# A two-layer transformer kernel: maxima split on VectorE, layer-1 stores and the last groups moved, and 209 TensorE passes that nobody reads

**Trace summary.** The page is one execution under the profiler, slowest core; times in us unless marked ns, Lnnn a source line. Parts: engine busy times, 40 slices in busy tenths (PEclk is TensorE's granted clock), DMA queues, the critical chain, the costliest instruction groups (busy, mean ns, idle before and its releaser), DMA issues.

```text
span 1314.4 us, 19946 instructions
## 1 busy us (share of the span) xinstructions
PE 1231.9 (94%) x6720; PEld 687.2 (52%) x6720; DVE 900.3 (68%) x1324; ACT 673.5 (51%) x1401; POOL 471.1 (36%) x738
## 2 busy tenths in 40 slices
PE   6899999999999999998999989999899999999957
PEld 5555555554545454544545545455455555555536
DVE  5766757577877678766887849878666686676323
ACT  3255656555655556555564435444445646545513
POOL 1242613024422433225213355443463443353430
PEclk9899999998999999998999969799796998987978
DMA  7746655675425733365335553344742553442220
GB/s 221 233 138 186 171 167 151 190 215 146 107 64 163 222 78 94 101 175 156 91 76 148 148 161 86 105 123 138 195 113 53 125 137 68 116 123 57 82 75 32
DMA packets 136592, 171.91 MB, mean 131 GB/s; under 512 B 31124, under 2 KB 61460, under 8 KB 136492
## 3 DMA queue, kind: packets, MB, share of 16 engines
q1 hardware_dynamic: 136492, 170.64, 47.3%
HBM read 92.94 MB, written 76.55 MB: 129 GB/s over the span
## 4 chain that ended last, share of the span: by engine, by line
PE 76%; DVE 6%; issue 5%; DMA 5%; POOL 4%; ACT 2%; SPq 2%; POOLq 0%; DVEq 0%; ACTq 0%
PE st L1141 14%; PE o L1158 13%; PE d L77 9%; PE s L1128 8%; PE d L78 8%; PE d L79 7%; PE s L1168 2%; DMA tmp<-recs_dram 2%; DVE row_max L852 2%; PE d L1232 1%; PE s L1232 1%; PE s L77 1%; PE d L1190 1%; PE s L1233 1%; PE d L1233 1%
## 5 line engine op out<-in xcount | busy, mean ns | idle before, releaser
L1019 ACT ACTIVATE probs<-st 128x512 f32<-128x512 f32 (+3 forms) x1024 | 479.3, 518 | 421.2 <-PE st L1141 418.6
L852 DVE TENSOR_REDUCE row_max<-s 128x2 f32<-128x1024 f32 (+3 forms) x512 | 518.6, 1019 | 64.9 <-PE s L1128 55.4
L1141 PE MATMUL st<-q_rows,k_rows 50*128 50x512 f32 (+3 forms) x1024 | 366.9, 429 | 17.5 <-ACT probs L1019 9.5
L1128 PE MATMUL s<-k_rows,q_rows 48*128 48x512 f32 (+3 forms) x1024 | 362.0, 433 | 11.8 <-ACT max_rows L1002 2.0
L1141 PEld LDWEIGHTS st<-q_rows,k_rows 50*128 50x128 f32 x1024 | 168.5, 194 | 300.6 <-ACT probs L1019 184.9
L1158 PE MATMUL o<-probs,v_all 128*17 128x512 f32 (+3 forms) x2048 | 239.8, 542 | 5.1 <-POOL probs L788 4.9
L850 DVE TENSOR_TENSOR s<-s,const 128x256 f32<-128x256 f32 x256 | 109.4, 427 | 132.6 <-PE s L1128 131.0
L1128 PEld LDWEIGHTS s<-k_rows,q_rows 48*128 48x128 f32 x1024 | 164.2, 194 | 44.6 <-issue 37.8
L77 PE MATMUL d<-w_hi,xT_hi 128*128 128x512 f32 x260 | 115.3, 443 | 9.3 <-POOL xT_lo L748 7.7
L787 POOL TENSOR_TENSOR gate<-zeros 128x1 f32<-128x1 f32 x128 | 24.6, 193 | 242.9 <-ACT probs L1019 242.5
L78 PE MATMUL d<-w_lo,xT_hi 128*128 128x512 f32 x260 | 106.1, 408 | 0.0
(11 more groups left out here) (158 smaller groups left out, 1574.8 us busy)
## 6 DMA issues: line engine op xcount, KB each, us to landing
q_rows<-qk_parts SPq DMA_DIRECT2D x128, 192.0 KB, 3.7
k_rows<-qk_parts SPq DMA_DIRECT2D x128, 192.0 KB, 4.6
qk_parts<-stage_hi SPq DMA_DIRECT2D x32, 512.0 KB, 2.8
qk_parts<-stage_lo SPq DMA_DIRECT2D x64, 256.0 KB, 3.8
att_dram<-o_rows SPq DMA_DIRECT2D x64, 256.0 KB, 3.0
qk_parts<-stage_hi SPq DMA_DIRECT2D x64, 256.0 KB, 3.8
xa<-in_L_attn_x SPq DMA_DIRECT2D x32, 256.0 KB, 4.0
tmp<-att_dram SPq DMA_DIRECT2D x32, 256.0 KB
```

The costliest lines, as they stand in the source:

```text
L852: dve.reduce_max(row_max[:, v % 2, qt, first:first + 2], scores(layer, i)[:, :, 0:n], AX_X)\
L1019: act.activation(probs[:, i % 2, h, q0:T], st_bank[h % 2][:, q0:T], ACT.Exp, scale=SCALE)\
L1128: mm = pe.matmul(scores(layer, i)[:, odd, 0:n], q_rows[at:at + QK_ROWS, v % 3, pair, qt * P:(qt + 1) * P], k_rows[at:at + QK_ROWS, v % 3, ...
L1141: pe.matmul(st_bank[h % 2][:, q0:T], k_rows[at:at + MAX_ROWS, v % 3, h // 2, k * P:(k + 1) * P], q_rows[at:at + MAX_ROWS, v % 3, h // 2, q ...
```

**Old kernel.**

| | before |
|---|---|
| device time, median of 3 runs | 1307.22 us (1303.78 to 1312.01) |
| the profiled execution's own time | 1316.1 us |
| its span | 1314.4 us |
| its mean granted TensorE clock | 0.939 |
| TensorE (PE) busy | 1231.9 us, 94% |
| VectorE (DVE) busy | 900.3 us, 68% |
| ScalarE (ACT) busy | 673.5 us, 51% |
| GpSimd (POOL) busy | 471.1 us, 36% |
| chain that ended last | PE 76%, DVE 6%, issue 5%, DMA 5%, POOL 4%, ACT 2% |

**Reference program.**

```python
x = x + attn0(layernorm(x))          # q,k,v = x @ qkvw + b; softmax(q k^T / 4) v; @ ow + ob
x = x + layernorm(x) @ dequantized.T + bias
x = x + attn1(layernorm(x))          # rotary q, k; causal softmax; @ wo.T
h = relu(s0 * layernorm(x) @ sign(k0)) * 2
h = relu(s1 * ei(h) @ sign(k1)) * 2  # ei: the last fifth of the channels times -4
x = x + s2 * ei(h) @ sign(k2)
```

**Patch.**

- Score maxima are split into their two parts on VectorE and one slot earlier; before, GpSimd did it.
- The low part of the attended values in the causal half is taken on VectorE (before: GpSimd); for the last sequence VectorE also multiplies the values by the reciprocals. The third group of the last sequence loads into `raw` and no longer into `tmp`, a slot earlier.
- The O products of the last sequence are cut into three parts (channels 0 and 1, 2, 3) and no longer two (0 to 2, 3); their x is loaded at one fixed slot.
- Each pair's store of layer-1 query and key parts is cut in two, in two slots.
- Some stages of the dense list start one to three slots later, and one budget is 8.5 and no longer 8 passes.
- 209 matmuls of 512 bfloat16 columns (`filler`) are issued into free dense banks in slots with fewer than 6 passes of dense work: 12 in slots -2 and -1, 18 in nine slots of layer 0 (2 each), 148 in the causal half (1 to 6 a slot), 31 in slots 268 to 272 of the tail. Nothing reads what they write.

```diff
 STAGES = (
     (START0, 0, 0, 0, FIRST, 0), (PRE0, 0, 1, 0, 0, 0), (PRE0, 0, 2, 0, 16, 0), (LAST0, 0, 3, 0, 32, 0),
-    (POST0, 0, 0, 1, 48, 0), (PRE1, 1, 0, 0, 60, 0),
-    (POST0, 0, 1, 1, 79, 0), (PRE1, 1, 1, 0, 91, 0),
-    (POST0, 0, 2, 1, 110, 0), (PRE1, 1, 2, 0, 122, 8),
-    (POST0, 0, 3, 1, 138, 7), (PRE1, 1, 3, 0, 138, 8),
+    (POST0, 0, 0, 1, 49, 0), (PRE1, 1, 0, 0, 61, 0),
+    (POST0, 0, 1, 1, 81, 0), (PRE1, 1, 1, 0, 93, 0),
+    (POST0, 0, 2, 1, 113, 0), (PRE1, 1, 2, 0, 125, 8),
+    (POST0, 0, 3, 1, 138, 7), (PRE1, 1, 3, 0, 138, 8.5),
     (POST1, 1, 0, 1, 170, 8), (POST1, 1, 1, 1, 202, 8), (POST1, 1, 2, 1, 234, 9),
     (LAST1, 1, 3, 1, STEPS + 1, 0),
 )
 
 
-
-
+LAST = STAGES[-1][4]
...
+                parts = ((0, 2), (2, 3), (3, 4))
+                units.append(Unit(kind, layer, b, n, first + n, first + 2 * QT + n, len(units), BEHIND_BANKS[n],
                                   on_bank.get(BEHIND_BANKS[n], -1), stage))
-                chunks[first + n].append((len(units) - 1, 0, KT - 1))
-                chunks[first + QT + n].append((len(units) - 1, KT - 1, KT))
+                for i, (begin, end) in enumerate(parts):
+                    chunks[first + QT * i + n].append((len(units) - 1, begin, end))
                 on_bank[BEHIND_BANKS[n]] = len(units) - 1
-                ends[stage, kind, n] = first + QT + n
-                s, turn = first + 2 * QT - 1, QT
+                ends[stage, kind, n] = first + 2 * QT + n
+                s, turn = first + 3 * QT - 1, QT
...
+def fillers():
+
+
+    fill = {-2: 6, -1: 6}
+    starts = [u for u in UNITS if u.slot >= 0]
+    for s in range(STEPS):
+        passes = sum((end - begin) * PASSES[UNITS[i].kind] / KT for i, begin, end in CHUNKS[s])
+        if passes < 6:
+            fill[s] = (2 if passes == 0 else 0) if s < CAUSAL else int(6 - passes)
+    fill.update(zip(range(LAST + 11, LAST + 16), (8, 7, 7, 3, 6)))
+    kept = {}
+    for s, n in fill.items():
+        u = next(u for u in starts if u.slot >= s)
+        if n and (u.prior < 0 or UNITS[u.prior].end < s):
+            kept[s] = n, u
+    return kept
...
+FILL_AT = fillers()
...
+def x_slot(u):
 
     if u.kind == "T" and u.layer == 0 and not STAGES[u.stage][3]:
-        return 5
-    return (1 if u.layer else 6) if u.kind == "O" else 0
+        return u.slot - 5
+    if u.kind == "O":
+        return STAGES[-1][4] + 3 if u.stage == len(STAGES) - 1 else u.slot - (1 if u.layer else 6)
...
-BY_GROUP = ((LAST - 7, LAST - 5, LAST - 3), (LAST - 6, LAST - 4, LAST - 2), (LAST - 2, LAST - 1, LAST - 1),
+
+BY_GROUP = ((LAST - 7, LAST - 5, LAST - 3), (LAST - 6, LAST - 4, LAST - 2), (LAST - 3, LAST - 1, LAST - 1),
             (LAST + 3, LAST + 3, LAST + 3))
...
+def low_by_vector(u):
+
+    return u.slot >= CAUSAL
...
+        def attended_tiles(u):
+
+            if by_group(u) and u.n == 2:
+                return raw[:, 0, :], raw[:, 1, :]
+            m = order_of("O", u.idx)
+            return tmp[:, 2 + m % 2, :], tmp[:, 4 + m % 2, :]
...
-                    for u in DONE_AT[s - 3]:
-                        if u.kind in "QK" and u.layer == 1:
-                            store_parts(u)
+                    for e in range(2):
+                        for u in DONE_AT[s - 3 - e]:
+                            if u.kind in "QK" and u.layer == 1:
+                                store_parts(u, (e,))
...
-                def max_split(v):
-                    maxima = row_max[:, v % 2, :, :].rearrange("p q (u o) -> p q o u", o=2)
-                    nothing = zeros[:, :, :].rearrange("p q (u o) -> p q o u", o=2)
-                    pool.wait_ge(s_max, 8 * (v + 1))
-                    wait(pool, maxT_done, v)
-                    pool.tensor_tensor(max_parts[:, :, :, 0, :], maxima, nothing, ALU.add).then_inc(part_step, 1)
-                    pool.wait_ge(part_step, v + 1)
-                    pool.tensor_tensor(max_parts[:, :, :, 1, :], maxima, max_parts[:, :, :, 0, :], ALU.subtract)\
-                        .then_inc(parts_ready, 1)
...
-                    if s % QT == 2 and 0 <= s + 2 < STEPS:
-                        max_split((s + 2) // QT)
...
-                    for u in SPLIT_AT[s]:
-                        if u not in TIMES_AT[s]:
-                            attended_low(u)
                     for u in TIMES_AT[s]:
-                        attended(u)
-                        if u in SPLIT_AT[s]:
+                        if not by_group(u):
+                            attended(u)
+                        if u in SPLIT_AT[s] and not low_by_vector(u):
...
+                def max_split(v):
+                    maxima = row_max[:, v % 2, :, :].rearrange("p q (u o) -> p q o u", o=2)
+                    nothing = zeros[:, :, :].rearrange("p q (u o) -> p q o u", o=2)
+                    dve.wait_ge(s_max, 8 * (v + 1))
+                    wait(dve, maxT_done, v)
+                    dve.tensor_tensor(max_parts[:, :, :, 0, :], maxima, nothing, ALU.add).then_inc(part_step, 1)
+                    dve.wait_ge(part_step, v + 1)
+                    dve.tensor_tensor(max_parts[:, :, :, 1, :], maxima, max_parts[:, :, :, 0, :], ALU.subtract)\
+                        .then_inc(parts_ready, 1)
...
+                def attended_low(u):
+                    m = order_of("O", u.idx)
+                    vals, hi, lo = attended_parts(u)
+                    dve.wait_ge(at_high, m + 1)
+                    dve.tensor_tensor(lo, vals, hi, ALU.subtract).then_inc(at_low, 1)
+
+                def attended(u):
+                    m = order_of("O", u.idx)
+                    vals, recs_of = attended_tiles(u)
+                    dve.wait_ge(at_in[m % 2], 32 * (m // 2 + 1))
+                    dve.tensor_tensor(vals, vals, recs_of, ALU.mult).then_inc(at_ready, 1)
...
+                    if s % QT == 1 and 0 <= s + 3 < STEPS:
+                        max_split((s + 3) // QT)
...
+                def filler(passes, u):
+                    bank_for(u)
+                    for _ in range(passes):
+                        pe.matmul(dense_bank[u.bank][:, :], const[:, 0:P // 2].bitcast(BF16), const[:, 0:2 * P].bitcast(BF16),
+                                  start=True, stop=True)
...
+                    if s in FILL_AT:
+                        filler(*FILL_AT[s])
```

More of the change, by code:

```diff
@@ L152, in list_units @@
             if stage == len(STAGES) - 1 and kind == "O":
-                units.append(Unit(kind, layer, b, n, first + n, first + QT + n, len(units), BEHIND_BANKS[n],
+                parts = ((0, 2), (2, 3), (3, 4))
+                units.append(Unit(kind, layer, b, n, first + n, first + 2 * QT + n, len(units), BEHIND_BANKS[n],
                                   on_bank.get(BEHIND_BANKS[n], -1), stage))
-                chunks[first + n].append((len(units) - 1, 0, KT - 1))
-                chunks[first + QT + n].append((len(units) - 1, KT - 1, KT))
+                for i, (begin, end) in enumerate(parts):
+                    chunks[first + QT * i + n].append((len(units) - 1, begin, end))
                 on_bank[BEHIND_BANKS[n]] = len(units) - 1
-                ends[stage, kind, n] = first + QT + n
-                s, turn = first + 2 * QT - 1, QT
+                ends[stage, kind, n] = first + 2 * QT + n
+                s, turn = first + 3 * QT - 1, QT
                 continue
@@ L224 @@
 PIECES = ([("ow", 0, k, 3 + 2 * k) for k in range(KT)] + [("ffn", 1, k, 12 + 4 * k) for k in range(KT)]
-          + [("qkv", n, k, 43 + KT * n + k if n < 2 else 52 + 2 * k) for n in range(3) for k in range(KT)])
+          + [("qkv", n, k, 43 + KT * n + k if n < 2 else 53 + 2 * k) for n in range(3) for k in range(KT)])
 PIECES += [("wo", 0, k, UNITS[FIND[PLACE[0, B - 1, 1], "F", QT - 1]].end + 1 + 2 * k) for k in range(KT)]
@@ L230 @@
 PIECE_AT = {slot: i for i, (_, _, _, slot) in enumerate(PIECES)}
-def x_ahead(u):
+def x_slot(u):
     if u.kind == "T" and u.layer == 0 and not STAGES[u.stage][3]:
-        return 5
-    return (1 if u.layer else 6) if u.kind == "O" else 0
+        return u.slot - 5
+    if u.kind == "O":
+        return STAGES[-1][4] + 3 if u.stage == len(STAGES) - 1 else u.slot - (1 if u.layer else 6)
+X_AT = defaultdict(list)
+for _u in UNITS:
+    X_AT[x_slot(_u)].append(_u)
 def loads_until(stage):
@@ L247, in by_group @@
     return u.stage == len(STAGES) - 1
-LAST = STAGES[-1][4]
-BY_GROUP = ((LAST - 7, LAST - 5, LAST - 3), (LAST - 6, LAST - 4, LAST - 2), (LAST - 2, LAST - 1, LAST - 1),
+BY_GROUP = ((LAST - 7, LAST - 5, LAST - 3), (LAST - 6, LAST - 4, LAST - 2), (LAST - 3, LAST - 1, LAST - 1),
             (LAST + 3, LAST + 3, LAST + 3))
@@ L486, in slice_free @@
             return max(before) + 1
+        def attended_tiles(u):
[3 more added lines that the diff above has]
+            return tmp[:, 2 + m % 2, :], tmp[:, 4 + m % 2, :]
         def attended_parts(u):
-            vals = tmp[:, 2 + order_of("O", u.idx) % 2, :]
+            vals, _ = attended_tiles(u)
             if by_group(u):
```

(44 more changed lines are left out.)

**After the run.** The edit saved 0.61% of the run time.

The changed kernel took 1304.01 us, median of 11 runs (1296.89 to 1308.2), beside 1310.8 us for the kernel before in the same series (11 runs, 1303.78 to 1321.61). The ratio is 0.9939, 95% interval 0.9914 to 0.9964: faster by 0.6%, some 8 us, where 35 us were forecast.

What follows compares the result with a forecast made beforehand. The prediction took TensorE to bound the kernel; from 1314 us, clock kept -53, passes +19, maxima split on VectorE +5 and finer groups, earlier split and tail clock -6 summed to -35 us: 1272 us, range 1246 to 1300 us.

Steps and rivals of the forecast that it cites:

- What bounds the kernel: Whole kernel: TensorE bounds it, busy nine tenths or more in most slices, and still busy where its clock falls.
- That the passes hold the clock: Mostly causal half: unread passes ahead of the falls keep the clock in about two thirds of 80 us lost: -53 us.
- About half to fall into idle time: Of the 166 passes outside tail and start (38 us), half fall into TensorE's idle time, half lengthen the slot: +19 us.
- What won clock is worth: Whole kernel: falls cost at most 80 us at mean clock 0.939; the clock kept was counted as -53 us of time.
- VectorE held the pace there: In 4 us as the clock fell, VectorE was busy 3.93 us, TensorE 3.11, so VectorE set the pace and TensorE idled.
- The ends lie in waits: The 31 passes in the tail and the 12 at the start lie in waits; no time was added for them.
- Split on VectorE +5 us: Splitting the maxima adds 128 small operations, up to 33 us, on VectorE, at its limit only in sparse slots: +5 us.
- finer last groups, the earlier split and clock in the tail -6 us: Finer last groups, the earlier split and passes in the tail at full clock together save time: -6 us.
- The rival in the forecast: Falls come from TensorE's waits before the passes; 38 us of passes and VectorE's work stay: 1335 us; chance of slower 0.06.

**Why the prediction was wrong.**

The forecast was 1272 us (1246 to 1300), 35 us faster; the kernel took 1304.01 us, 0.9939 of the kernel before (0.9914 to 0.9964), some 8 us faster. The main cause of the outcome: the unread passes win back two thirds of the lost clock, as forecast, but TensorE pays for them with most of their own 45 us. 209 further passes in the same slots made the kernel 25 us slower (1328.97 us, ratio 1.0117 to the kernel before), and the first 209 are worth only 8 to 10 us in all, since the changed kernel without them took 1312.08 us (ratio 1.0013).

- **What bounds the kernel: right.** TensorE does, and where its clock falls it is still busy: 32.60 of 36.20 us at a mean clock of 0.76 in one stretch of the changed kernel without passes.
- **That the passes hold the clock: right, in size too.** The forecast had 53 us of clock come back. In the middle execution the mean clock was 0.942 or 0.944 in the kernel before (two series) and 0.983 in the changed one, which is 51 to 54 us.
- **"About half to fall into idle time", +19 us for all passes: the step that failed.** The forecast let 29 of the passes' 48 us vanish in idle time: half of the 38 us in the slots, and all of the 43 passes at the ends. TensorE's idle time was 83.8 us in the changed kernel without passes and 62.9 us with them (in the version that splits the maxima on GpSimd), so only some 21 us did. In eight stretches with 136 passes, a second 136 at full clock took 21 us for 29 us of work, 71%; all 209 at that rate cost 32 us, an estimate, and over the whole kernel the second 209 cost 23 to 35 us. The forecast had read the idle time from one 4 us window in which TensorE was busy 3.11 us, with the clock already falling in it. At full clock, eight slots had 2.1 us of idle time in 34.7 us; the first 20 passes there cost 2.3 us of their 4.3, and the next 20 cost 4.1. So half was right for the first passes in that place, but they stand there for nothing, as the clock was full without them.
- **What won clock is worth: too high.** The forecast counted it in full. If the passes cost 32 us and bring 8 to 10 us net, they won 40 to 42 us, from the 49 us of clock between the changed kernel without them (0.946) and with them (0.983). In the kernel before, with passes alone, the same price and 14 to 16 us net make it 46 to 48 us of 60. That is some four fifths in both, an estimate; if the passes cost less than 32 us, it is less. Which of TensorE's waits hold the rest was not separated: in one stretch with a fall it idles 3.6 us without passes and 3.2 us with them.
- **"VectorE held the pace there": half right.** VectorE was busy 3.93 us of 4, but TensorE was close behind: two sparse slots took 3.05 and 2.62 us without passes, 3.43 and 3.44 us with six each, and 4.72 and 4.74 us with twelve each.
- **The ends lie in waits: not shown.** With only the 43 passes at the ends the kernel took 1310.00 us against 1312.08 us without any, within the intervals, so they cost no more than they bring. But seven of the passes behind the last slots take 1.51 us of the chain that ended last, and with 37 further ones from slot 255 on the stretch to the end became 7.8 us longer, their whole work.
- **Split on VectorE +5 us, finer last groups, the earlier split and clock in the tail -6 us: the sum of -1 us was too good.** All moves without the passes gave 1.0013, some 2 us slower; the kernel before with nothing but passes took 1297.52 us (0.9890), better than the whole change. So the moves gave nothing that can be measured, and beside the passes they cost 1 to 12 us. With the split put back on GpSimd the time was 1299.97 us (0.9902): that is near the +5 us, but the intervals overlap, and which move costs it stays open.

Put together: clock -40 to -42 us, passes +32 us, and moves +2 us as they stand alone: -6 to -8 us, against -53, +19 and -1 in the forecast. The terms for clock and passes are estimates that hang together: only their sum, -8 to -10 us, is measured, and it has some 5 us of uncertainty either way.

The rival in the forecast, 1335 us because the clock falls all the same, did not occur: the clock held.

**What to carry to other kernels.**

Work issued to keep TensorE's clock up is no free filling where TensorE is itself the busiest engine: count most of the passes' own time, against the clock that a fall behind them would lose. To place them only ahead of falls is what these figures suggest (20 of them stood at full clock and cost 2.3 us); no run here tried it. Before trusting a window's idle time, read it at full clock and over whole stages, since a window that contains the fall mixes cause and effect. Then double the dose once: what the second helping costs, where no clock is left to win, is the most that the first one hides in its own price (in the eight slots above 4.1 us for the second, 2.3 us for the first).

**What the runs showed that was not expected.**

- A stretch of full clock with 35.73 us busy of 36.30 and one with a fall, at 0.76, took the same time for the same useful work (36.3 and 36.2 us). So a full clock and a busy engine did not mean progress: the difference was 48 unread passes.
- The clock fell without a long silence of TensorE. Without passes, slots 147 and 148 (5.7 us) hold 1.1 us of TensorE idle time in pieces of 0.5 us at most, and the clock is at half from the next slot on; in this view of that kernel, which has the two slots and then slot 149:

```profile
762.60:765.60 3.00, 2.45 (x18) 1.19 (x17) 2.93 (x7) 1.99 (x6) 1.04 (x3) 1.00 0.13 26
765.60:768.20 2.60, 2.04 (x17) 0.93 (x16) 1.50 (x3) 2.54 (x6) 2.60 (x3) 0.95 0.55 185
768.20:774.00 5.80, 4.30 (x15) 1.65 (x15) 3.22 (x7) 1.87 (x5) 2.81 (x4) 0.50 1.01 235
```

- With the split of the maxima on VectorE its busy time rose by 47 us (900.3 to 947.6 us without the passes, the low parts of the attended values included), and the time moved by 0.13%, within its interval (0.9980 to 1.0046).
